# Router work moved into the convolution's row loop, angles moved behind the experts, and the masked attention's row transposes set one tile back

### Which function is being tuned?

```python
# 1. masked self attention with biases, 16 heads of 16
out = softmax(causal(q @ k.T / 4)) @ v
x = layernorm(x + out @ wo.T + bo)
# 2. long convolution over the context, gated by x (per head of 8 channels)
kv = einsum('bhil,bhjl->bijhl', ctx, ctx)
y = causal_conv(kv, ssm_kernel) + kv * D
x = layernorm(x + einsum('bijhl,bhil->bjhl', y, x))
# 3. eight experts, two for each row, weights and rows quantised in blocks of 32
scores = sigmoid(x @ gate_w.T)
_, sel = top_k(scores + expert_bias, 2)      # weights: chosen scores over their sum
routed = x * weight; xq = qdq(routed); h = silu(h1) * h3; hq = qdq(h); out = hq @ qdq(w2).T
x = layernorm(x + shared(x) + routed_sum)
# 4. self attention   5. cross attention with cos/sin(pos * freq)   6. sixteen experts, top 4
```

### What was edited?

In the masked attention the transposes of a tile's normalised result come one period later (k-3), with two buffers `xn`, so one more period is peeled; quantising stays in the same twelve periods. The output bias is added by a one-row matmul into the same sum, and not by VectorE any more. In the convolution's row loop TensorE also transposes row b-2 of X and multiplies it with the gate, and ScalarE copies it to `xT`, which is now a tile of the whole program; the Tanh stands at the end of that stage. The gate is loaded with the convolution's weights. The eight steps of the angles stand on VectorE beside the last eight rows of the shared expert, and the two Sin tables on ScalarE behind them. Two tiles of the cross attention use the room of `xT`.

```diff
@@ -99,18 +99,18 @@
     back(NB - 1)
 
 
-def periods(eng, period):
+def periods(eng, period, first=1, last=2):
 
 
     def peeled(k):
         period(k, k % 2, lambda i: 0 <= k + i < NB)
 
-    peeled(0)
-    peeled(1)
-    with eng.Fori(1, NB // 2 - 1) as j:
+    for k in range(2 * first):
+        peeled(k)
+    with eng.Fori(first, NB // 2 - 1) as j:
         for u in range(2):
             period(2 * j + u, u, lambda i: True)
-    for k in range(NB - 2, NB + 2):
+    for k in range(NB - 2, NB + last):
         peeled(k)
 
 
...
@@ -314,6 +314,7 @@
         dback, fence = sem("dve_back"), sem("fence")
         PG = NH // 4
         GROUPS = (0, 2, 1, 3)
+        span = (2, 3) if to_conv else (1, 2)
         if mxw:
             mx_dram, mxq = mxw
             NBL = WROWS * D // BL
...
@@ -412,9 +413,8 @@
                     if c == 0:
                         pe.wait_ge(v_in, b + 1)
                         if to_conv:
-                            pe.wait_ge(nT_in, b)
-                        else:
-                            pe.wait_ge(y_read, b)
+                            pe.wait_ge(nT_in, count(b - 1))
+                        pe.wait_ge(y_read, b)
                     pe.wait_ge(pT_in, b * PG + 3 + c)
                     for e in range(2):
                         for t in range(4):
...
@@ -432,15 +432,19 @@
 
                 def output(b):
                     pe.wait_ge(o_ready, b + 1)
+                    if biases:
+                        nc.tensor.matmul(ps_y[:, 0, :], ones_row[0:1, :], bo[0:1, :], start=True, stop=False)
                     for c in range(KC):
                         m = nc.tensor.matmul(ps_y[:, 0, :], oT[:, c, :], w["wo"][:, c, :],
-                                             start=c == 0, stop=c == KC - 1)
+                                             start=c == 0 and not biases, stop=c == KC - 1)
                     m.then_inc(y_done, 1)
 
-                def result_transposed(b):
+                def result_transposed(b, u):
                     pe.wait_ge(xn_ready, b + 1)
+                    pe.wait_ge(nT_in, b)
+                    pe.wait_ge(y_read, min(b + 2, NB) if isinstance(b, int) else b + 2)
                     for c in range(KC):
-                        m = nc.tensor.transpose(ps_o[:, 1, c, :], xn[:, c * P:(c + 1) * P], ident[:])
+                        m = nc.tensor.transpose(ps_o[:, 1, c, :], xn[u][:, c * P:(c + 1) * P], ident[:])
                     m.then_inc(nT_done, 1)
 
                 def period(k, u, has):
...
@@ -451,8 +455,8 @@
                     if has(-1):
                         probs_transposed(k - 1, 0)
                         probs_transposed(k - 1, 1)
-                    if has(-2) and to_conv:
-                        result_transposed(k - 2)
+                    if has(-3) and to_conv:
+                        result_transposed(k - 3, 1 - u)
                     if has(-1):
                         probs_transposed(k - 1, 2)
                         probs_transposed(k - 1, 3)
...
@@ -553,11 +557,12 @@
                     nc.vector.tensor_copy(mask[:], g["causal"][:, :].unsqueeze(1).to_broadcast([P, 4, P]))
                 if biases:
                     nc.vector.tensor_scalar(bqs[:], bqk[:, 0, :], float(HD) ** -0.5, None, ALU.mult)
+                    nc.vector.memset(ones_row[:], 1.0)
                 nc.vector.memset(one[:], 1.0)
                 nc.vector.memset(vz[0][:], 0.0)
                 nc.vector.memset(vz[1][:], 0.0).then_inc(zeros_set, 1)
                 dve.wait_ge(zeros_set, 1)
-                cb = Chain(dve, dback, 3 if biases else 2)
+                cb = Chain(dve, dback, 2)
 
                 def keys(b):
                     dve.wait_ge(qk_done, b + 1)
...
@@ -604,20 +609,16 @@
                     dve.wait_ge(y_done, b)
                     nc.vector.tensor_tensor(oT[:], ps_o[:, 0], recT[:], ALU.mult).then_inc(o_ready, 1)
 
-                def result(b):
+                def result(b, u):
                     cb.start(b)
                     dve.wait_ge(y_done, b + 1)
-                    m = nc.vector.tensor_tensor(res[:], ps_y[:, 0, :], X[:, b, :], ALU.add)
-                    if biases:
-                        cb.link(m)
-                        m = nc.vector.tensor_tensor(res[:], res[:], bo[:], ALU.add)
-                    m.then_inc(y_read, 1)
+                    nc.vector.tensor_tensor(res[:], ps_y[:, 0, :], X[:, b, :], ALU.add).then_inc(y_read, 1)
                     dve.wait_ge(y_read, b + 1)
                     layer_norm_stats(nc, cb.link, res[:], stats, mv, ve, fence).then_inc(ve_ready, 1)
                     dve.wait_ge(rstd_ready, b + 1)
                     if to_conv:
-                        dve.wait_ge(nT_done, b)
-                        nc.vector.tensor_scalar(xn[:], res[:], mv[:, 0:1], rstd[:, 0:1], ALU.subtract,
+                        dve.wait_ge(nT_done, count(b - 1))
+                        nc.vector.tensor_scalar(xn[u][:], res[:], mv[:, 0:1], rstd[:, 0:1], ALU.subtract,
                                                 ALU.mult).then_inc(xn_ready, 1)
 
                     nc.vector.tensor_scalar(X[:, b, :], res[:], mv[:, 0:1], rstd[:, 0:1], ALU.subtract,
...
@@ -640,7 +641,7 @@
                     cw.end()
 
                 def period(k, u, has):
-                    quantise = mxw and not isinstance(k, int)
+                    quantise = mxw and (not isinstance(k, int) or 2 <= k < NB - 2)
                     if has(-1):
                         reciprocals(k - 1, 1 - u)
                     if has(0):
@@ -656,11 +657,11 @@
                     if quantise:
                         weights_rounded(k - 2, u)
                     if has(-1):
-                        result(k - 1)
+                        result(k - 1, 1 - u)
 
                 keys(0)
                 values_in(0, 0)
-                periods(dve, period)
+                periods(dve, period, *span)
 
             @block.gpsimd
             def _(pool):
...
@@ -769,7 +774,24 @@
                         m = nc.tensor.transpose(yT[u][:, c * P:(c + 1) * P], os_[u][:, c, :], ident[:])
                     m.then_inc(oT_done, 1)
 
-                rounds2(pe, row, nothing)
+                def route(b, u):
+
+                    pe.wait_ge(x_out, b + 1)
+                    pe.wait_ge(xT_in, count(b - 1))
+                    for c in range(KC):
+                        m = nc.tensor.transpose(rT[u][:, c, :], X[:, b, c * P:(c + 1) * P], ident[:])
+                    m.then_inc(rT_done, 1)
+                    pe.wait_ge(xT_in, b + 1)
+                    for c in range(KC):
+                        m = nc.tensor.matmul(ps_l[:, b, :], xT[:, b, c, :], gate[:, c, :], start=c == 0, stop=c == KC - 1)
+                    m.then_inc(l_done, 1)
+
+                for b in range(NB):
+                    row(b, b % 2)
+                    if b >= 2:
+                        route(b - 2, b % 2)
+                route(NB - 2, 0)
+                route(NB - 1, 1)
 
             @block.scalar
             def _(act):
...
@@ -788,7 +810,14 @@
                     act.wait_ge(oT_done, count(b - 1))
                     nc.scalar.copy(os_[u][:], outT[:, :, :, b]).then_inc(os_in, 1)
 
-                rounds2(act, row, nothing)
+                def route(b, u):
+                    act.wait_ge(rT_done, b + 1)
+                    nc.scalar.copy(xT[:, b], rT[u]).then_inc(xT_in, 1)
+
+                rounds2(act, row, one_behind(route))
+                route(NB - 1, 1)
+                act.wait_ge(l_done, NB)
+                nc.scalar.activation(th[:], ps_l, ACT.Tanh, scale=0.5)
 
             @block.vector
             def _(dve):
...
@@ -1093,15 +1105,9 @@
                             hidden_transposed(k - 2)
                             group_down(k - 2, e.pop(k - 2))
 
-                rows_transposed(0)
-                rows_transposed(1)
-                pe.wait_ge(w.sem, w.total)
-                for i in range(NPAIR):
-                    logits(i)
-                    if i + 2 < NPAIR:
-                        rows_transposed(i + 2)
                 for i in range(WG):
                     weights_transposed(i)
+                pe.wait_ge(w.sem, w.total)
                 shared_rows(0, FIRST)
                 pe.wait_ge(wt_in, WG)
                 pe.wait_ge(map_ready, 1)
...
@@ -1113,11 +1119,6 @@
 
             @block.scalar
             def _(act):
-                for i in range(NPAIR):
-                    act.wait_ge(qT_done, i + 1)
-                    nc.scalar.copy(xT[:, QROWS * i:QROWS * i + QROWS], ps_r[i % 2][:]).then_inc(qT_in, 1)
-                act.wait_ge(l_done, NPAIR)
-                nc.scalar.activation(th[:], ps_l, ACT.Tanh, scale=0.5).then_inc(tanh_ready, 1)
                 for i in range(WG):
                     act.wait_ge(wt_done, i + 1)
                     dst = w13q[:, i].rearrange("p c o -> p (c o)") if i < E else w2q[:, 2 * (i - E):2 * (i - E) + 2].rearrange("p e c o -> p (e c o)")
...
```

(97 more changed lines are left out.)

### Where does the old version spend its time?

One profiled execution on the slowest core, in us unless ns is written; L12 is line 12 of the kernel. 1 busy time (PEld: TensorE's weight loads), 2 busy tenths in 40 slices (PEclk: granted clock), 3 DMA queues, 4 the chain that ended last, 5 costly groups with the idle time before them and its releaser, 6 DMA issues. The chain is left out here.

```text
span 2099.0 us, 29834 instructions
## 1 busy us (share of the span) xinstructions
PE 1651.3 (79%) x8262; PEld 1095.5 (52%) x8262; DVE 1249.0 (60%) x2802; ACT 895.8 (43%) x2802; POOL 677.7 (32%) x662
## 2 busy tenths in 40 slices
PE   5666668745454658868999999999998877999975
PEld 3444543234232346644666666666665644777643
DVE  3888849967978635545656666566656241232255
ACT  3555530024244147764555555455554311333311
POOL 0222236411412701114343444344343056000174
PEclk9888879856677779999999999999999788999987
DMA  3111440010022300020000000000010332333332
GB/s 100 41 37 37 179 168 0 0 37 10 28 68 76 90 14 13 12 113 8 6 6 7 7 5 5 7 7 5 5 48 0 136 100 100 100 104 103 94 101 87
DMA packets 68343, 108.51 MB, mean 52 GB/s; under 512 B 9819, under 2 KB 55515, under 8 KB 67547
## 3 DMA queue, kind: packets, MB, share of 16 engines
q1 hardware_dynamic: 58563, 83.26, 11.9%
q0 software_dynamic: 8704, 23.08, 3.5%
q10 hardware_dynamic: 1008, 1.31, 0.2%
HBM read 60.04 MB, written 41.29 MB: 48 GB/s over the span
## 5 line engine op out<-in xcount | busy, mean ns | idle before, releaser
L1599 ACT ACTIVATE x_prob<-x_s,x_nb,x_rs 128x256 f32<-128x256 f32 x256 | 142.7, 563 | 183.5 <-DVE x_nb L1708 183.1
L503 ACT ACTIVATE a_prob<-a_ps_s,a_nmax 128x128 f32<-128x128 f32 x512 | 180.8, 392 | 0.6 <-DVE a_nmax L593 0.5
L2208 POOL DMA_INDIRECT m_got<-moe_out,m_slot_u x64 | 61.5, 961 | 237.1 <-DMA moe_out<-m_ysb 210.8
L1766 POOL TENSOR_TENSOR x_qr<-x_own,x_other 128x512 f32<-128x512 f32 x64 | 81.0, 1266 | 160.6 <-DVE x_other L1651 135.4
L1509 PE MATMUL x_s<-x_kT,x_qT 128*128 128x256 f32 x512 | 132.4, 382 | 0.0
L1458 PE MATMUL x_F<-w_x_wq,x_xT 128*128 128x512 f32 x256 | 121.9, 599 | 7.0 <-ACT x_kT L1590 7.0
L1527 PE MATMUL x_o<-x_pT,x_v 128*128 128x512 f32 x256 | 122.3, 600 | 6.1 <-ACT x_pT L1607 6.1
L1933 PE MATMUL m_bank<-mxq,m_xT 128*128 128x352 f32 x256 | 100.7, 526 | 28.2 <-DVE m_hs L2126 27.7
L503 ACT ACTIVATION_READ_ACCUMULATOR a_prob<-a_ps_s,a_nmax 128x1 f32 x512 | 118.4, 231 | 0.0
L1535 PE MATMUL x_p<-w_x_wo,x_oT 128*128 128x256 f32 x512 | 113.2, 379 | 0.0
L2140 DVE TENSOR_TENSOR m_h<-m_bank,m_sl 128x176 f32<-128x176 f32 x79 | 27.0, 342 | 142.9 <-ACT m_sl L2086 142.9
(11 more groups left out here) (319 smaller groups left out, 4039.2 us busy)
## 6 DMA issues: line engine op xcount, KB each, us to landing
moe_in<-zero SPq DMA_DIRECT2D x20, 512.0 KB, 14.4
m_xs<-moe_in SPq DMA_DIRECT2D x79, 128.0 KB, 2.1
moe_out<-m_ysb SPq DMA_DIRECT2D x79, 128.0 KB, 1.7
a_wv<-in_L_ffn_mxw SPq DMA_DIRECT2D x12, 512.0 KB, 3.5
w_ex_gu<-in_L_ffn_expert_gu SPq DMA_DIRECT2D x1, 5632.0 KB
mx_out<-mx_ysb SPq DMA_DIRECT2D x10, 512.0 KB, 3.2
a_xs<-X SPq DMA_DIRECT2D x32, 128.0 KB, 3.0
w_ex_down<-in_L_ffn_expert_down SPq DMA_DIRECT2D x1, 2816.0 KB
```

Of the source, the lines that this page charges most:

```text
L503: m = nc.scalar.activation(prob[:, h, :], ps_s[:, bank, at, :], ACT.Exp, bias=nmax[:, bank, at:at + 1], accum_out=sums[u][:, h:h + 1])
L1599: m = nc.scalar.activation(prob[i % 2][:, e, :], ps_s[i % 2][:, e, :], ACT.Exp, bias=nb[:, h:h + 1], scale=rs[u][:, h:h + 1], accum_out=su ...
```

### What were the times without the change?

| what | value |
|---|---|
| time, median of 3 runs | 2100.8 us (2099.39 to 2103.66) |
| profiled execution | 2100.8 us, span 2099.0 us |
| masked attention, from about 46 us to | 300 us |
| convolution's heads, until its row loop | 418.39 us |
| row loop, first copy 418.39 to last store of X | 454.06 us |
| a pair of rows in the steady row loop | 4.36 us |
| router, first transpose to end of Tanh | 455.07 to 478.99 us |
| router, two tiles: 4 transposes / copy / 8 gate matmuls | 1.09 / 0.59 / 1.71 us |
| ScalarE's copies of transposed weights | 479.58 to 491.59 us |
| routed rows scaled and quantised, from | 491.43 us |
| second half of the shared expert with the combination | about 690 to 740 us |

### What was predicted before the run?

VectorE was taken to set the pace in the attention's quantising periods, with a barrier after each moved stage. Attention -24, router -23, row loop +9 and angles +9 sum to -29: 2072 us, range 2060 to 2087.

### Faster or slower?

New time over old: 0.9865, so faster.

The changed kernel takes 2072.85 us, median of four runs (2069.81 to 2075.16), against 2100.74 us before (2099.39 to 2103.66). The ratio is 0.9865, 95% interval 0.9853 to 0.9877: 27.9 us faster. The profiled execution took 2069.81 us with a span of 2068.0 us, so its stages add up to 31.0 us, three more than the medians differ: it was the quickest of the four.

What follows compares the result with a forecast made beforehand.

Steps and rivals of the forecast that it cites:

- Attention, -24 forecast: Masked attention: twelve quantising periods, paced by VectorE, each 1.9 us shorter, plus four small ones, about -24 us.
- The bias, put at 1.3 us a period: Attention: without VectorE's 1.77 us bias add statistics come earlier, but GpSimd's power still waits for its multiply; about 1.3 us won.
- The transposes, put at 0.6 us a period: Attention: TensorE's 4.17 us stand goes, but VectorE gains only ScalarE's earlier handover, about 0.6 of 1.31 us before the keys.
- Router, -23 forecast: Head of the expert stage: weight transposes begin with the stage and rows are scaled some 23 us sooner, -23 us.
- Row loop, +9 forecast: Convolution's row loop: 2.6 to 2.7 us a row against 2.18, and some 2.5 us for the last row's routing, +9 us.
- the four gate matmuls, put at 0.45 us: Row loop: the gate adds about 0.45 us of TensorE work a row.
- the two pairs of transposes, put at 0.69 us each: Row loop: TensorE's existing 0.69 us of transposes per row, and another 0.69 us for the router's, at half clock.
- The way to a slower kernel, a chain of 4 us a row: Row loop becomes round trips (+29), angles cost 15.5, VectorE wins only 0.44 us a period (-7): about 2115 us; slower 0.06.
- Angles, +9 forecast: Beside the shared expert's rows: VectorE's idle time, waits for gathers and GpSimd, takes in some of the angles, +9 us.

### Why was the prediction right, and where its steps were off?

**The main cause is the attention.** With only the attention's part of the change the kernel took 2072.8 us, 28.7 less than before, and with only the router and the angles moved 2098.4 us, 3.1 less; the whole change took 2072.85 us. The prediction of 2072 us gave -24 to the attention and -5 to the rest (router -23, row loop +9, angles +9), and that division held. Inside the attention and inside the row loop some terms were off in opposite directions, so that the sum hit is in part luck.

**Attention, -24 forecast, about -29 measured.** In the profiled executions the convolution's first product came at 267.7 us instead of 296.7. Three terms were mis-sized. The forecast took 1.9 us off a period of 17.16 us, the length of the one that it read; the eleven distances between residual adds before averaged 17.45 us (17.16 to 18.39), and after 15.10, so 2.35 us came off. Of the wait before the keys it gave back 0.6 us, where the same wait of 1.31 us was 0.47 after, that is 0.84. And it put 1.2 us on the four periods at the end, where the last three distances went from 34.8 to 31.8 us. This last gain isn't in every execution: in three other kernels with the same attention these distances took 36.1 to 36.3 us and the first product came at 272.3 to 273.9 us, which is the -24 of the forecast.

**The bias, put at 1.3 us a period: right by the period, less in the total.** The normalised row now begins 2.50 us after the residual add instead of 3.89, which is 1.39 less. With the bias add put back on VectorE it took 1.78 us again, until GpSimd's 1.92 us multiply was over, the periods grew by 1.4 us and the kernel by 12.4 us (2085.28), against 15.6 for twelve periods of 1.3 us. That the statistics would be ready early and the power on GpSimd would still wait for the multiply is in the trace after: VectorE waits 1.08 us for it. The Trainium skill, page "SBUF — State Buffer", section "SBUF: two separate sides", says that an operation of VectorE with two inputs in SBUF and one of GpSimd that reads SBUF exclude each other for a whole instruction; the trace agrees: the add with both inputs in SBUF took 1.77 us beside the multiply and 0.42 without it, while the statistics with one input took 0.43 us in the middle of the multiply (201.19, GpSimd busy from 200.77 for 1.91 us).

**The transposes, put at 0.6 us a period: the step that was furthest off.** The prediction said that VectorE sets the pace and that TensorE's stand of 4.17 us a tile is worth only what ScalarE hands over sooner, 7 us over twelve periods. With the transposes put back alone, and the bias still in the matmul, the kernel took 2089.03 us, 16.2 above the whole change (its five runs lie between 2081.83 and 2094.62). What the prediction overlooked is that TensorE, after such a stand, goes on with the projections that the keys wait for. In the profiled execution of that kernel, its slowest, the level of the clock fell from 1.00 to 0.50 during the stand of 2.78 us and was still 0.50 when the projections began. They took 3.4 us instead of 2.1, and VectorE waited 2.20 us for the keys instead of 0.47. Over eight periods the granted clock was 0.80 there against 0.92 with the transposes late. The Trainium skill, page "TensorE: Matmul & The Clock Gate", section "What's actually happening", ties the clock to how busy TensorE has been of late; the trace agrees in so far as the level fell while TensorE stood. The stand's length alone doesn't give the clock, though: the kernel before stood 4.17 us a tile and was granted 0.89 over eight periods. How much of the 16.2 us is the wait and how much the clock, no run separates.

**The two parts nearly add up.** Counted from the kernel with only router and angles moved (2098.4 us), the bias in the matmul alone gave 9.4 us (2089.03), the late transposes alone 13.1 us (2085.28), and both 25.6 us (2072.85). So the forecast had the attention's sum nearly right and its split wrong: some 16 us for the bias and 7 for the transposes, where the runs show 9 to 12 and 13 to 16. In the slowest execution of the kernel with the bias alone the gain was only 0.3 us a period (17.03 us against 17.34), as VectorE's wait for the keys grew from 1.3 to 2.4 us on average.

**Router, -23 forecast, -23.4 measured.** From the stage's first transpose to the first scaled row it was 36.4 us before and 12.9 after. With the router as a block again the kernel took 2087.76 us, 14.9 more, close to these 23.4 less the row loop's 8.9. Of the 12.9 us that are left VectorE waits 4.95 for the load of the expert bias, which is issued only in that stage; the prediction didn't look at it. The change moved the gate's load ahead but not this one; what moving it would give, no run shows.

**Row loop, +9 forecast, +8.9 measured.** A row takes 2.56 us on average against 2.18, as TensorE's work and one wait for ScalarE's copy now make the pace (VectorE waits 0.73 to 0.78 us a row for TensorE), and the last row's transposes, copy, gate and Tanh stand behind the last store. Two terms of the row were off and cancelled: the four gate matmuls, put at 0.45 us, hold TensorE for 0.88 us (eight of them had taken 1.71 in the router before), while the two pairs of transposes, put at 0.69 us each, overlap and take 1.1 together. The way to a slower kernel, a chain of 4 us a row, did not come, as everything of row b-2 is ready when TensorE asks for it. TensorE is busy 32.35 of 45.58 us there, against 10.61 of 37.00 before, and its clock stayed at 0.50, the 1.2 GHz level, in both.

**Angles, +9 forecast, +11.2 measured.** The prediction hoped that VectorE's idle time would take in some 6.5 of the 15.5 us; it took in 4.3, though VectorE had been idle 16.5 of the 53.6 us there. GpSimd grew with it, which the prediction did not count: its 32 gathers took 40.7 us instead of 30.9, and one beside a 2.27 us step of the angles took 2.38 us, where one took 0.97 us on average before. Moving the angles gained little: with the router in the row loop but the angles left in front the kernel took 2074.53 us, 1.7 more, within the spread of the runs. So of the router's 23.4 us only 3.1 were left in the end, since the old router's time had hidden the angles for nothing, and in the row loop and in the tail there was less to hide behind.

What stays open: 2.1 us of the profiled executions' difference are lost again between the shared expert's end and the end of the span, in stages whose code the change leaves alone but for the place of two tiles. The attention has no part in it: from that last store to the end it was 1360.1 us before and 1359.7 with the attention changed alone, and 1361.2 with router and angles alone, 1362.2 in the whole change. What in the router's or the angles' part costs it, no run tells. And the two parts alone, 28.7 and 3.1 us, add up to more than the 27.9 of the whole. The spreads, some 5 us in the kernels with the new attention, are wide enough for that.

### What carries over to other kernels?

Work that one engine does in the shadow of another's is free only while the shadow is there: before a 24 us block is moved into a loop with gaps, add up what ran beside it, and what the loop's own round trip costs. When it is moved beside another engine's work, ask whether that work gets longer too, as the gathers did here. In a software pipeline whose pace one engine seems to set, look for a second path of nearly the same length through an engine that stands, and read the clock of the work behind the stand; ending the stand was worth at least about as much as the instruction taken from the busiest engine (16.2 and 12.4 us in the medians, with runs that overlap). And read several periods before one is multiplied: the one read here was the shortest of eleven.

### What did the runs show of the hardware that I had not expected?

The same attention code takes different times from execution to execution. With the attention changed alone the four runs took 2076.40, 2069.75, 2075.85 and 2069.72 us. In the profiled executions of four kernels with this attention, the convolution began at 267.7 us with a granted clock of 0.91 from 60 us on, and in the three others at 272.3, 273.5 and 273.9 us with 0.88 to 0.89. Most of it lies in the last periods, after the quantising. Windows from the thirteenth residual add to the sixteenth, in the changed kernel and in the one with the router as a block again:

```profile
231.03:262.86 31.83, 24.76 (x227) 17.97 (x220) 13.81 (x34) 20.83 (x85) 5.37 (x7) 0.89 0.96 389
```
```profile
231.11:267.40 36.29, 29.58 (x224) 20.11 (x220) 13.97 (x34) 20.91 (x85) 5.35 (x7) 0.78 0.83 336
```

VectorE, ScalarE and GpSimd are busy for the same time in both, TensorE 4.8 us longer at the lower granted clock, and the stretch is 4.5 us longer. What makes an execution go one way or the other isn't decided by anything that a run here varied.

In the row loop after the change TensorE is busy 32.35 of 45.58 us, in stretches broken by waits of 0.55 to 0.64 us, and the granted clock is 0.50 from its start to its end.
